# Attention with a convolution ahead and behind: TensorE takes the main loop by single tiles in place of pairs

**Profile.** One profiled execution on the slowest core, in us unless ns is written; L12 is line 12 of the kernel. 1 busy time (PEld: TensorE's weight loads), 2 busy tenths in 40 slices (PEclk: granted clock), 3 DMA queues, 4 the chain that ended last, 5 costly groups with the idle time before them and its releaser, 6 DMA issues.

```text
span 450.7 us, 10375 instructions; the slowest of 8 cores (445.8 to 450.7 us)
## 1 busy us (share of the span) xinstructions
PE 429.8 (95%) x3313; PEld 342.8 (76%) x3313; DVE 368.3 (82%) x606; ACT 323.0 (72%) x617; POOL 59.7 (13%) x57
## 2 busy tenths in 40 slices
PE   1799899999999999999999999999999999999994
PEld 0577667888888788888888788878788888878783
DVE  4588868996899799988998789978998799876555
ACT  3587578888767677767766776767776776678882
POOL 2647960120000010001000000001000100000000
PEclk9999969999999999999999999999999999999999
DMA  7420100000000010002000200001000200020201
GB/s 193 156 68 0 37 0 1 3 1 0 2 2 1 19 55 1 1 1 73 1 0 1 68 7 1 0 20 55 1 1 2 71 1 1 2 64 11 69 2 37
DMA packets 7762, 11.65 MB, mean 26 GB/s; under 512 B 1884, under 2 KB 2782, under 8 KB 7710
## 3 DMA queue, kind: packets, MB, share of 16 engines
q1 hardware_dynamic: 7422, 10.68, 8.3%
q10 hardware_dynamic: 288, 0.30, 0.3%
HBM read 7.81 MB, written 3.15 MB: 24 GB/s over the span
## 4 chain that ended last, share of the span: by engine, by line
PE 92%; DVE 2%; issue 2%; DMA 2%; ACT 0%; DVEq 0%; SPq 0%; ACTq 0%
PE acc_bank L468 29%; PE m_bank L387 13%; PE s_bank L442 13%; PE s_bank L448 13%; PE s_bank L443 13%; DMA w_in<-w_parts 1%; PE s_bank L416 1%; PE s_bank L411 1%; PE s_bank L403 1%; PE s_bank L400 1%; PE s_bank L405 1%; DMA k_hi<-neg_shifted 1%; PE y_bank L502 1%; PE y_bank L515 1%; PE y_bank L514 1%
## 5 line engine op out<-in xcount | busy, mean ns | idle before, releaser
L652 ACT ACTIVATE p_hi<-s_bank 128x512 f16<-128x512 f32 x255 | 151.5, 594 | 98.9 <-PE s_bank L448 98.1
L813 DVE TENSOR_TENSOR p_lo<-s_bank,p_hi 128x512 f16<-128x512 f32 x255 | 175.2, 687 | 51.7 <-ACT s_bank L653 49.6
L727 DVE TENSOR_REDUCE part_max<-m_bank 128x1 f32<-128x512 f32 x246 | 165.3, 684 | 12.2 <-PE m_bank L387 10.8
L653 ACT ACTIVATE s_bank<-s_bank 128x512 f32<-128x512 f32 x255 | 152.1, 596 | 0.0
L468 PE MATMUL acc_bank<-v_ops,p_hi 128*128 128x193 f16 x1024 | 146.7, 248 | 0.0
L468 PE MATMUL acc_bank<-v_ops,p_lo 128*128 128x97 f16 x1024 | 141.8, 209 | 0.1
L468 PEld LDWEIGHTS acc_bank<-v_ops,p_lo 128*128 128x128 f16 x1024 | 95.9, 98 | 31.7 <-issue 31.6
L442 PE MATMUL s_bank<-k_lo,q_hi 96*128 96x512 f32 x255 | 108.6, 426 | 1.1 <-DVE p_lo L813 1.1
L468 PEld LDWEIGHTS acc_bank<-v_ops,p_hi 128*128 128x128 f16 x1024 | 100.9, 99 | 2.5 <-issue 2.4
L387 PE MATMUL m_bank<-q_hi,k_max 96*128 96x512 f32 x246 | 101.9, 414 | 0.5 <-DVE part_max L727 0.5
L448 PE MATMUL s_bank<-k_hi,q_hi 97*128 97x512 f32 x255 | 102.0, 400 | 0.4 <-DMA k_hi<-neg_shifted 0.4
(11 more groups left out here) (127 smaller groups left out, 252.0 us busy)
## 6 DMA issues: line engine op xcount, KB each, us to landing
x_stage<-x_parts SPq DMA_DIRECT2D x16, 256.0 KB, 6.3
y_sb<-x SPq DMA_DIRECT2D x8, 384.0 KB, 3.6
y<-y_sb SPq DMA_DIRECT2D x14, 192.0 KB, 2.1
y<-y_sb SPq DMA_DIRECT2D x4, 96.0 KB, 2.2
w_in<-w_parts ACTq DMA_DIRECT2D x2, 144.0 KB, 5.2
k_hi<-neg_shifted SPq DMA_DIRECT2D x8, 2.0 KB, 1.9
wd_in<-wd SPq DMA_DIRECT2D x1, 72.8 KB
ident<-identity SPq DMA_DIRECT2D x1, 64.0 KB, 6.2
```

The source lines that it names most:

```text
L652: nc.scalar.activation(p_hi[:, g % P_RING, :], s, ACT.Exp, scale=SCALE)
L653: nc.scalar.activation(s, s, ACT.Exp, scale=SCALE).then_inc(p_done, 1)
L727: nc.vector.tensor_reduce(part_max[:, kt, qb:qb + 1], bank[:, :], axis=AX.X, op=ALU.max)\
L813: nc.vector.tensor_tensor(p_lo[:, g % P_RING, :], s_bank[g % S_RING][:, :], p_hi[:, g % P_RING, :], ALU.subtract).then_inc(p_lo_done, 1)
```

**Timings so far.**

| what | value |
|---|---|
| time, median of 3 runs | 451.35 us (451.19 to 451.58) |
| span of the profiled execution, slowest core | 450.7 us |
| spans of the eight cores | 445.8 to 450.7 us |
| TensorE matmul busy | 429.8 us, 95% |
| VectorE busy | 368.3 us, 82% |
| ScalarE busy | 323.0 us, 72% |
| GpSimd busy | 59.7 us, 13% |
| chain that ended last, TensorE's share | 92% |

**Task.**

```python
t = jnp.einsum('bchw,oc->bohw', x, Wt) + bt[None, :, None, None]      # x: (8, 192, 64, 64)
Q, V, K = t[:, :96], t[:, 96:192], t[:, 192:]                         # each flattened to (B, 96, 4096)
score = jnp.einsum('bcq,bck->bqk', Qf, Kf) / jnp.asarray(RDK, x.dtype)
index = jax.nn.softmax(score, axis=1)                                 # over the queries
out = jnp.einsum('bcq,bqk->bck', Vf, index).reshape(B, LATENT, H, W)
out = jnp.einsum('bchw,oc->bohw', out, Wd) + bd[None, :, None, None]
return out + x
```

**Change tried.** TensorE's main loop takes one tile at a time: scores of tile t, then P times V of tile t - 2. Only the last four tiles of the last key block keep the old pairs. The loops of the other engines, the buffers and the semaphores' counts are as before.

```diff
             for c in range(CHUNKS):
-                for first in range(0, QT, 2):
-                    pair = range(first, first + 2)
+                for first in [t for t in range(QT) if c < CHUNKS - 1 or t < QT - 4 or t % 2 == 0]:
+                    pair = range(first, first + (2 if c == CHUNKS - 1 and first >= QT - 4 else 1))
                     scored = pair
                     if c == CHUNKS - 1 and first >= QT - 4:
                         scored = [*pair, QT - 1, QT - 2] if first == QT - 4 else []
```

**Outcome.** The edit cost 2.4% of the run time.

The kernel with single tiles took 462.19 us (median of 4 runs, 460.13 to 462.83) against 451.29 us before (median of 4, 451.19 to 451.58): 1.0236 times as long, 95% interval 1.0211 to 1.0261. It is slower by 10.9 us.

The account below looks back on a forecast made before the run. The prediction took TensorE to bound the main loop and summed 451.35 + 6.9 (passages) + 3 (block starts) + 1 (first key block) = 462.2 us. It predicted 462 us, range 456 to 467, slower at 0.90.

Parts of the forecast that it names:

- That smoother spacing can win nothing: Main loop: TensorE is busy all but about half a microsecond per 50 us, so smoother tile spacing can win almost nothing.
- The way to the other side: Main loop: modelled starts overstate the passage and even spacing removes hidden short waits, ending near 449 us; faster given 0.06.
- The passages: TensorE's main loop: about 125 more passages from 32-bit to 16-bit products and back, about 0.055 us each, 6.9 us.
- The waits at the block starts: First P times V of a block waits for copied sums: 0.3 to 0.6 us at seven starts, about 3 us.
- Key block 0: First key block: P times V comes one tile of scores earlier while ScalarE also copies the turned V; 1 us allowed.

**Why the prediction was right, and which of its sizes were not.**

The main cause of the 10.9 us, which the forecast named, is two costs of nearly the same size, both of TensorE, which sets the end: a new wait at the start of each of the last seven key blocks, 5.1 us together, and 125 more passages between 32-bit score products and 16-bit P times V products, about 5 us together. Experiments separated them: with only the first four tiles of those blocks taken singly, which brings the waits and 14 passages, the kernel took 457.5 us, and with 82 passages added and no wait 454.1 us, both against 451.7. With key block 0, about half a microsecond of wait more, this gives 10.6. Another half microsecond in key block 0 stays unexplained, against which a wait of 0.4 us for a small load, in key block 3 before, is gone.

- **That smoother spacing can win nothing.** Right. TensorE had 0.9 us of listed waits between 60 and 440 us before, so there was nothing to win back. The way to the other side, short waits hidden in busy time that even spacing would remove, fell: with one pair in each of seven blocks put back the kernel took 457.2 us, and its other tiles, though evenly spaced, were no faster; blocks 1 and 2 took 49.2 us against 48.66 before, which is 15 passages of 0.04.
- **The passages, forecast as 125 at 0.055 us, 6.9 us.** Right in kind, too large in size. In the kernel in pairs, moving one 32-bit product for the maxima per pair in between its two P times V, which adds 82 passages and leaves all else, took 454.1 us against 451.7, and five of the six blocks with 12 passages each grew by 0.44 to 0.49 us: 0.04 us each, 5.0 us for 125. The price was read from one block of products, as the remainder of 1.29 - 1.24 us from starts given to 0.01. And it is the remainder of a joined block, 0.054; a split one leaves 0.78 - 4 x 0.126 - 0.23 = 0.046, so that the split adds 2 x 0.046 - 0.054 = 0.04, which two short blocks against a long one (1.56 against 1.52 us) show at once.
- **The waits at the block starts, for ScalarE's and VectorE's copies of the finished sums, forecast as 0.3 to 0.6 us at seven starts, about 3 us.** The mechanism was right, the size too small: the step into the first P times V grew from 0.24 to 0.92 us at five starts, 0.96 at one and 1.18 at the last, 5.1 us in all. From the end of tile 1's scores to the new product passed 2.0 us, of which TensorE's own work filled 1.3, where 1.4 was forecast. ScalarE's two exponentials and copy took 1.5 us of it, less than the 1.7 forecast. What made it long were the hand-overs, which were named but hardly priced: 0.15 us from the end of the scores to ScalarE's first exponential, and 0.35 us from the end of ScalarE's copy to TensorE's product. And the last block was taken like the others, though no product for the maxima fills the wait there, so that it is 0.26 us longer. The cause is shown from both sides: taking tiles 0 to 3 of those blocks singly and all others in pairs took 457.5 us against 451.7, with the same waits in the same places; putting tiles 2 and 3 back as a pair in the changed kernel brought it from 462.2 to 457.2 us.
- **Key block 0, forecast as 1 us because P times V follows its scores earlier while ScalarE copies the turned V.** The size was about right: between cores that kept their clock key block 0 grew by 1.6 us, of which 0.6 are its 15 passages at 0.04 us, counted above, and 1.0 is left. (The median over all cores, also 1.0 us but with the passages, is blurred by a fall of the clock on some of them.) The reason was only partly right. TensorE's wait at the block's start is for VectorE and not for ScalarE's copy; it went from 1.1 us before the scores of tile 3 to 1.6 us before the first P times V, since those scores no longer fill it. The other 0.5 us came in small steps between tiles 4 and 30, with no listed wait; what they are wasn't settled.

The first two costs were off by -1.9 us (passages) and +2.1 us (waits), and the errors cancel. The closeness of the forecast 462 us to 462.19 is partly that luck; each of the three lay within a factor of two.

**What to carry to other kernels.**

When one engine sets the end, even spacing of the others' input wins nothing, and what counts is how often the engine changes its kind of work and whether each wait still has enough of its own work in front of it. Count the lead in products, for the tightest place (here the first P times V of a new accumulation, behind a copy that queues after two exponentials), and add the hand-over at both ends. A price per passage is best read as two short runs against one long one, not as the remainder over a steady rate; and the lead is only needed where the wait is, so one pair per block bought back five of the eleven microseconds.

**What the runs showed of the hardware.**

The length of key block 0 depends on the clock. In the changed kernel core 4 was granted half of TensorE's clock for nearly 7 us, core 1 was not (columns: the stretch in us, its length, then busy time and instructions of TensorE products, weight loads, VectorE, ScalarE, GpSimd, then the granted clock, DMA share and GB/s):

```profile
54.00:56.00 2.00, 1.43 (x12) 1.28 (x12) 1.24 (x3) 0.82 (x3) 2.00 (x3) 1.00 0.01 1
56.00:58.00 2.00, 0.41 (x3) 0.10 (x1) 1.55 (x3) 2.00 (x6) 2.00 (x3) 0.78 0.00 0
58.00:60.00 2.00, 1.95 (x11) 1.71 (x11) 1.77 (x3) 1.29 (x3) 2.00 (x3) 0.50 0.00 0
60.00:62.00 2.00, 2.00 (x12) 1.47 (x11) 0.20 (x2) 1.08 (x2) 2.00 (x3) 0.50 0.00 0
62.00:64.00 2.00, 2.00 (x12) 1.34 (x11) 1.11 (x2) 0.98 (x2) 1.45 (x2) 0.51 0.00 0
64.00:68.00 4.00, 4.00 (x34) 2.95 (x33) 2.24 (x5) 2.94 (x7) 0.00 (x0) 1.00 0.00 0
```

The same of core 1:

```profile
60.00:62.00 2.00, 2.00 (x19) 1.60 (x16) 1.49 (x3) 1.54 (x4) 1.86 (x3) 1.00 0.00 0
```

At a granted clock of 0.50 (1.2 GHz) 32-bit products started 0.43 us apart, at 1.00 (2.4 GHz) 0.23, and both stretches from 60 to 62 us read as 2.00 us busy. Before the fall, at about 57.1 us, core 4 had stood in waits of 0.3 and 0.9 us and was in one of 1.6 us. Core 1 had the same three waits and kept its clock. The kernel before has the same fall on six of its eight cores: their block 0 took 51.4 to 52.1 us, on the two others 49.1. As the time is that of the slowest core, this is 2 to 3 us which is in the time with either order of the tiles: in all six profiled executions the slowest core is one on which the clock fell, and there block 0 took 2.7 to 3.0 us more than on cores that kept it, so the differences between the kernels don't come from it. Whether the longer wait at the start of block 0 makes the fall more frequent isn't shown: it came on 19 of 32 cores with block 0 in pairs and on 12 of 16 with single tiles. The Trainium skill, "TensorE: Matmul & The Clock Gate", section "What's actually happening", says that the default is the throttled clock and that activity releases it; the trace of core 4 agrees in so far as the fall came amid waits, and that of core 1 shows that the same waits don't always bring it.

Also unexpected was how steady the price of a passage is in the blocks behind the first: 0.04 us whether the 32-bit product behind P times V is a score product (L442) or one for the maxima (L387). What within it costs, the width of the data, the number of rows or the weight load without a lead, wasn't separated.
